# First cross attention: output products as three f32r terms, with copies and transposes moved

## The diff under test

The output product becomes three f32r terms, like the q product: ScalarE copies the weighed context out of PSUM as its high half, VectorE subtracts that for the low half, and the folded weights are cut in the same way at the start. The copy of the transposed probabilities goes from VectorE to ScalarE. On TensorE the transposes of k go behind the weighing. In the setup ScalarE makes the high halves of Wq, and the folding uses eight PSUM banks in place of two.

```diff
-            fold = w(H * D, "p (h n) -> p h n", h=H)
+            fold_hi = nc.alloc_sbuf_tensor_at("fold2_high", [P, H * D], F32R, ...)
+            fold_lo = nc.alloc_sbuf_tensor_at("fold2_low", [P, H * D], F32R, ...)
+            o_hi = nc.alloc_sbuf_tensor_at("o2_high", [P, 2 * T4], F32R, ...)
+            o_lo = nc.alloc_sbuf_tensor_at("o2_low", [P, 2 * T4], F32R, ...)
...
# TensorE
                 for h in range(H):
-                    if h >= 2:
-                        pe.wait_ge(fold_sb, h - 1)
-                    nc.tensor.matmul(bank[b_k + h % 2][:, 0:D], wvT2[:, h, :], wo2[:, h, :], start=True, stop=True).then_inc(folded, 1)
+                    if h >= 8:
+                        pe.wait_ge(fold_low, h - 7)
+                    nc.tensor.matmul(bank[h % 8][:, 0:D], wvT2[:, h, :], wo2[:, h, :], start=True, stop=True).then_inc(folded, 1)
...
                 def project_y(n, q):
-                    pe.wait_ge(o_sb, NQ * n + q + 1)
-                    for h in range(QUAD):
-                        m = nc.tensor.matmul(b_y[:, 0:D], oT[:, q % 2, h, :], fold[:, QUAD * q + h, :],
+                    pe.wait_ge(o_low, NQ * n + q + 1)
+                    terms = [(part, wt, h) for h in range(QUAD) for part, wt in ((o_hi, fold_hi), (o_hi, fold_lo), (o_lo, fold_hi))]
+                    for j, (part, wt, h) in enumerate(terms):
+                        m = nc.tensor.matmul(b_y[:, 0:D], part[:, q % 2, h, :], wt[:, QUAD * q + h, :],
...
                         run(3, project_y)
+                        run(2, weigh)
                         run(0, transpose_k)
-                        run(2, weigh)
# ScalarE
                 for h in range(H):
+                    if h % 4 == 0:
+                        nc.scalar.activation(wq_hi[:, :, cols], wq2[:, :, cols], ACT.Copy).then_inc(wq_high, 1)
                     act.wait_ge(folded, h + 1)
-                    nc.scalar.activation(fold[:, h, :], bank[b_k + h % 2][:, 0:D], ACT.Copy).then_inc(fold_sb, 1)
+                    nc.scalar.activation(fold_hi[:, h, :], bank[h % 8][:, 0:D], ACT.Copy).then_inc(fold_high, 1)
...
-                    nc.scalar.activation(oT[:, q % 2], bank_q[b_oT], ACT.Copy).then_inc(o_sb, 1)
+                    nc.scalar.activation(o_hi[:, q % 2], bank_q[b_oT], ACT.Copy).then_inc(o_high, 1)
+
+                def copy_pT(n, q):
+                    nc.scalar.activation(probT[:, q % 2], bank_q[b_pT], ACT.Copy).then_inc(pT_sb, 1)
...
+                        run(2, copy_pT)
                         run(0, copy_qT)
                         run(1, exps)
                         run(2, copy_oT)
# VectorE
-                for q in range(NQ):
-                    nc.vector.tensor_copy(wq_hi[:, :, cols], wq2[:, :, cols]).then_inc(wq_cut, 1)
-                for q in range(NQ):
-                    nc.vector.tensor_tensor(wq_lo[:, :, cols], wq2[:, :, cols], f32(wq_hi[:, :, cols]), ALU.subtract).then_inc(wq_cut, 1)
+                for h in range(H):
+                    if h % 4 == 0:
+                        nc.vector.tensor_tensor(wq_lo[:, :, cols], wq2[:, :, cols], f32(wq_hi[:, :, cols]), ALU.subtract).then_inc(wq_cut, 1)
+                    dve.wait_ge(fold_high, h + 1)
+                    nc.vector.tensor_tensor(fold_lo[:, h, :], bank[h % 8][:, 0:D], f32(fold_hi[:, h, :]), ALU.subtract).then_inc(fold_low, 1)
+
+                def low_o(n, q):
+                    wait_past(dve, o_used, NQ * n + q - 1)
+                    dve.wait_ge(o_high, NQ * n + q + 1)
+                    nc.vector.tensor_tensor(o_lo[:, q % 2], bank_q[b_oT], f32(o_hi[:, q % 2]), ALU.subtract).then_inc(o_low, 1)
...
-                def copy_pT(n, q):
-                    nc.vector.tensor_copy(probT[:, q % 2], bank_q[b_pT]).then_inc(pT_sb, 1)
...
+                        run(3, low_o)
                         run(0, sum_k)
                         run(0, mean_k)
                         run(0, sum_q)
                         run(1, maxima)
-                        run(2, copy_pT)
                         run(0, mean_q)
                         run(1, negate)
```

More of the change, by code:

```diff
@@ L851, in stage2 @@
             f32 = lambda v: v.bitcast(F32)
-            fold = w(H * D, "p (h n) -> p h n", h=H)
+            fold_hi = nc.alloc_sbuf_tensor_at("fold2_high", [P, H * D], F32R, offset=work_at + 4 * (NWQ + NHS))[:, :].rearrange("p (h n) -> p h n", h=H)
+            w(H * D)
+            fold_lo = nc.alloc_sbuf_tensor_at("fold2_low", [P, H * D], F32R, offset=even_at + 4 * (NWQ + H * DH + H * CD))[:, :].rearrange("p (h n) -> p h n", h=H)
+            o_hi = nc.alloc_sbuf_tensor_at("o2_high", [P, 2 * T4], F32R, offset=work_at + 4 * (NWQ + NHS + H * D))[:, :].rearrange("p (s h t) -> p s h t", s=2, h=QUAD)
+            w(2 * T4)
+            o_lo = nc.alloc_sbuf_tensor_at("o2_low", [P, 2 * T4], F32R, offset=even_at + 4 * (NWQ + H * DH))[:, :].rearrange("p (s h t) -> p s h t", s=2, h=QUAD)
             pair = lambda: w(2 * T4, "p (s h t) -> p s h t", s=2, h=QUAD)
-            k_tok, q_tok, kT, qT, prob, probT, oT = (pair() for _ in range(7))
+            k_tok, q_tok, kT, qT, prob, probT = (pair() for _ in range(6))
             ctx_sb = w(CD)
@@ L869, in stage2 @@
             QSTEPS = 12
-            folded, fold_sb, setup = sem("folded"), sem("fold_sb"), sem("setup")
+            folded, fold_high, fold_low, setup = sem("folded"), sem("fold_high"), sem("fold_low"), sem("setup")
             ctx_in, ctxT_in = sem("ctx_in"), sem("ctxT_in")
@@ L877, in stage2 @@
             z_inv, p_norm, pT_ps, pT_sb = sem("z_inv"), sem("p_norm"), sem("pT"), sem("pT_sb")
-            o_ps, o_sb, o_used = sem("o"), sem("o_sb"), sem("o_used")
+            o_ps, o_high, o_low, o_used = sem("o"), sem("o_high"), sem("o_low"), sem("o_used")
+            wq_high = sem("wq_high")
             qs = sem("quant_step")
@@ L897, in _ @@
                 for h in range(H):
-                    if h >= 2:
-                        pe.wait_ge(fold_sb, h - 1)
-                    nc.tensor.matmul(bank[b_k + h % 2][:, 0:D], wvT2[:, h, :], wo2[:, h, :], start=True, stop=True).then_inc(folded, 1)
-                pe.wait_ge(fold_sb, H)
-                pe.wait_ge(wq_cut, 2 * NQ)
+                    if h >= 8:
+                        pe.wait_ge(fold_low, h - 7)
+                    nc.tensor.matmul(bank[h % 8][:, 0:D], wvT2[:, h, :], wo2[:, h, :], start=True, stop=True).then_inc(folded, 1)
+                pe.wait_ge(fold_low, H)
+                pe.wait_ge(wq_high, NQ)
+                pe.wait_ge(wq_cut, NQ)
                 def project_k(n, q):
@@ L953, in weigh @@
                         pe.wait_ge(ctx_in, 16 * n + 16)
-                    pe.wait_ge(o_sb, NQ * n + q)
+                    pe.wait_ge(o_low, NQ * n + q)
                     pe.wait_ge(pT_sb, NQ * n + q + 1)
@@ L960, in project_y @@
                         pe.wait_ge(s.x_new, n)
-                    pe.wait_ge(o_sb, NQ * n + q + 1)
-                    for h in range(QUAD):
-                        m = nc.tensor.matmul(b_y[:, 0:D], oT[:, q % 2, h, :], fold[:, QUAD * q + h, :],
-                                             start=(q == 0 and h == 0), stop=(q == NQ - 1 and h == QUAD - 1))
+                    pe.wait_ge(o_low, NQ * n + q + 1)
+                    terms = [(part, wt, h) for h in range(QUAD) for part, wt in ((o_hi, fold_hi), (o_hi, fold_lo), (o_lo, fold_hi))]
+                    for j, (part, wt, h) in enumerate(terms):
+                        m = nc.tensor.matmul(b_y[:, 0:D], part[:, q % 2, h, :], wt[:, QUAD * q + h, :],
+                                             start=(q == 0 and j == 0), stop=(q == NQ - 1 and j == len(terms) - 1))
                     m.then_inc(o_used, 1)
@@ L984, in _ @@
             def _(act):
+                wait_weights(act, 2)
                 for h in range(H):
+                    if h % 4 == 0:
+                        cols = slice(h // 4 * T4, (h // 4 + 1) * T4)
+                        nc.scalar.activation(wq_hi[:, :, cols], wq2[:, :, cols], ACT.Copy).then_inc(wq_high, 1)
                     act.wait_ge(folded, h + 1)
-                    nc.scalar.activation(fold[:, h, :], bank[b_k + h % 2][:, 0:D], ACT.Copy).then_inc(fold_sb, 1)
+                    nc.scalar.activation(fold_hi[:, h, :], bank[h % 8][:, 0:D], ACT.Copy).then_inc(fold_high, 1)
                 act.wait_ge(setup, 1)
@@ L1021, in copy_oT @@
                     act.wait_ge(o_ps, NQ * n + q + 1)
-                    nc.scalar.activation(oT[:, q % 2], bank_q[b_oT], ACT.Copy).then_inc(o_sb, 1)
+                    nc.scalar.activation(o_hi[:, q % 2], bank_q[b_oT], ACT.Copy).then_inc(o_high, 1)
+                def copy_pT(n, q):
+                    wait_past(act, o_ps, NQ * n + q - 1)
+                    act.wait_ge(pT_ps, NQ * n + q + 1)
+                    nc.scalar.activation(probT[:, q % 2], bank_q[b_pT], ACT.Copy).then_inc(pT_sb, 1)
                 def body(i, on):
@@ L1042, in _ @@
```

(17 more changed lines are left out.)

## The program it belongs to

```python
q = rmsnorm((hidden_states @ Wq).reshape(B, Sq, H, D), gq)
k = rmsnorm((encoder_hidden_states @ Wk).reshape(B, Skv, H, D), gk)
v = (encoder_hidden_states @ Wv).reshape(B, Skv, H, D)
scores = jnp.einsum('bqhd,bkhd->bhqk', q, k) * scale
attn = jax.nn.softmax(scores, axis=-1)
out = jnp.einsum('bhqk,bkhd->bqhd', attn, v)
return out.reshape(B, Sq, H * D) @ Wo
```

## Where the time went without the edit

| what | value |
|---|---|
| median of 3 runs | 1490.19 us (1487.13 to 1490.35) |
| the profiled execution: time, span | 1492.05 us, 1490.2 us |
| busy over the span: PE, DVE, ACT, POOL | 1355.4, 1018.7, 764.8, 622.0 us |
| busy in the 70 us from 330 to 400: PE, DVE, ACT, POOL | 69.70, 56.21, 42.89, 42.93 us |
| granted TensorE clock from 330 to 400 | 1.00 |
| first and last output product of stage 2 (start) | 173.9, 619.8 us |

### One profiled run, no edit

The page is one execution under the profiler, slowest core; times in us unless marked ns, Lnnn a source line. Parts: engine busy times, 40 slices in busy tenths (PEclk is TensorE's granted clock), DMA queues, the critical chain, the costliest instruction groups (busy, mean ns, idle before and its releaser), DMA issues. The chain is left out here.

```text
span 1490.2 us, 27482 instructions
## 1 busy us (share of the span) xinstructions
PE 1355.4 (91%) x7730; PEld 1065.9 (72%) x7730; DVE 1018.7 (68%) x3476; ACT 764.8 (51%) x2221; POOL 622.0 (42%) x624
## 2 busy tenths in 40 slices
PE   5887899999999999799889998799999999988992
PEld 2665677777777777578757776678888888866882
DVE  4897578878887877658678887544546566565464
ACT  3343456666666666466367776455545555531230
POOL 4442556656666665244434444011212423323353
PEclk7999999999999999999889999899999999989996
DMA  7002000000000000290099000520000100002356
GB/s 262 18 0 89 2 7 6 4 4 6 4 4 5 5 4 6 73 312 5 9 350 331 31 2 1 146 87 1 15 1 3 35 8 15 15 16 72 111 162 212
DMA packets 57619, 90.82 MB, mean 61 GB/s; under 512 B 5408, under 2 KB 52000, under 8 KB 56096
## 3 DMA queue, kind: packets, MB, share of 16 engines
q1 hardware_dynamic: 53680, 79.06, 16.7%
q0 software_dynamic: 3840, 10.56, 2.0%
HBM read 76.95 MB, written 46.86 MB: 83 GB/s over the span
## 5 line engine op out<-in xcount | busy, mean ns | idle before, releaser
L1054 DVE CUSTOM_DVE_ANT_0 work<-work 128x128 f32<-128x128 f32 x512 | 133.9, 315 | 60.6 <-ACT work L997 48.3
L2113 POOL TENSOR_TENSOR arena_odd<-arena_odd,work 128x512 f32<-128x512 f32 x64 | 66.4, 1038 | 236.6 <-DVE work L2046 236.4
L1968 ACT ACTIVATE arena_odd<-arena_odd,work 128x128 f32<-128x128 f32 x256 | 99.6, 390 | 118.4 <-DVE work L2037 118.4
L1015 ACT ACTIVATE work<-bank,work 128x128 f32<-128x128 f32 x256 | 113.7, 454 | 54.4 <-DVE work L1094 54.4
L1905 PE MATMUL bank<-work,arena_odd 128*128 128x256 f32 x512 | 121.2, 379 | 1.4 <-ACT arena_odd L1975 1.4
L963 PE MATMUL bank<-work 128*128 128x256 f32 x512 | 121.2, 380 | 0.7 <-ACT work L1022 0.7
L922 PE MATMUL bank<-ident,work 128*128 128x128 f32 x768 | 106.2, 274 | 10.2 <-POOL work L1196 6.9
L2031 DVE TENSOR_TENSOR arena_odd<-bank,arena_odd 128x512 f32<-128x512 f32 x64 | 44.2, 691 | 94.9 <-PE bank L1881 92.9
L1905 PEld LDWEIGHTS bank<-work,arena_odd 128*128 128x128 f32 x512 | 96.4, 189 | 17.4 <-ACT arena_odd L1975 2.7
L1872 PE MATMUL bank<-h_parts,fold_qk_parts 128*128 128x512 f32 x384 | 104.0, 407 | 4.1 <-DVE h_parts L2016 4.1
L916 PE MATMUL bank<-wq_high_and_h 128*128 128x512 f32 x256 | 106.3, 496 | 0.0
(11 more groups left out here) (290 smaller groups left out, 3521.7 us busy)
## 6 DMA issues: line engine op xcount, KB each, us to landing
h_rows<-in_pad_rows SPq DMA_DIRECT2D x16, 2080.0 KB, 33.2
work<-h_rows SPq DMA_DIRECT2D x48, 130.0 KB, 2.4
x_resid<-in_x SPq DMA_DIRECT2D x4, 512.0 KB, 5.4
arena_even<-in_L_xattn_Wq SPq DMA_DIRECT2D x1, 2048.0 KB, 7.6
arena_even<-in_L_xattn_Wo SPq DMA_DIRECT2D x1, 2048.0 KB, 16.6
arena_odd<-in_L_ffn_w_gate_up SPq DMA_DIRECT2D x1, 2048.0 KB, 8.5
arena_odd<-in_wqT SPq DMA_DIRECT2D x1, 2048.0 KB, 8.2
arena_odd<-in_L_xattn_Wo SPq DMA_DIRECT2D x1, 2048.0 KB, 11.2
```

Source lines behind the costliest of these rows:

```text
L1015: a = nc.scalar.activation(prob[:, q % 2, h, :], bank[b_S][:, h * P:h * P + P], ACT.Exp, bias=nmx[:, g:g + 1], scale=rq[:, g:g + 1], accum ...
L1054: t = nc.vector.tensor_tensor_reduce(junk[:, h, :], v, v, 1.0, 0.0, ALU.mult, ALU.add, ssq[:, QUAD * q + h:QUAD * q + h + 1])
L1968: a = nc.scalar.activation(prob[:, u % 4, h, :], prob[:, u % 4, h, :], ACT.Exp, bias=nmx[:, u % 4, h:h + 1], accum_out=z[:, u % 4, h:h + 1])
```

## Forecast, written ahead of the run

TensorE was taken to set the pace: 19 us gained over 64 quads, less 4 for waits and 1 for setup, gives 14 us less, 1476 us. It named 1475 us, range 1465 to 1487.

## Measured

Run time stayed within half a per cent, down by 0.37%.

| what | before | after |
|---|---|---|
| median of 5 runs each | 1489.86 us | 1483.93 us (1482.40 to 1484.64) |
| ratio of the times, 95% interval | | 0.9963 (0.9952 to 0.9973) |
| the profiled execution: time, span | 1492.05, 1490.2 us | 1483.98, 1482.2 us |
| folding to the first k product | 11.05 us | 12.90 us |
| the first two batches (8 quads) | 58.59 us | 55.45 us |

A forecast was written before the change was run, and what follows sets the result against it.

The forecast's parts named there:

- The gain on TensorE: TensorE's quad: twelve f32r products replace eight records, 0.30 us less per quad, 19 us over 64 quads.
- The setup: Setup at the start: four ScalarE copies and sixteen subtractions replace four VectorE copies, about 1 us more, once.
- VectorE's load: VectorE per quad: loses a 0.68 us copy, gains a subtraction of like size, staying about 5.7 us within 6.74.
- the waits worked out from it: Quads that also carry quantisation and normalisation: new waits, 0.05 to 0.1 us a quad on average, 3 to 6 us.
- the later transposes as a small wait: TensorE's later k transposes leave VectorE less time before the next sums of squares; counted within 3 to 6 us of waits.
- The forecast's strongest case for a slower kernel: Loop of ScalarE's copy, VectorE's low halves and sums, and exponentials outlasts TensorE's quad: at 7.15 us a quad, 1497 us.

## Looking back

### Why the prediction was wrong: the path moved off TensorE

**The gain on TensorE was right.** The forecast took 0.30 us a quad off TensorE from the pace of other f32r products. Undisturbed quads went from 7.04 to 6.74 us. (Its sum gave 1476 us, 1 us above the time that it names.)

**The setup was under-sized.** It was put at 1 us more and took 1.85 us (11.05 to 12.90 us from the folding to the first k product); the granted clock from 135.5 to 140 us was 0.50 there and 0.62 before. In the four variants with 0.62 the same setup took 12.20 to 12.57 us, 1.2 to 1.5 more. The emptying of the pipeline, which the forecast left out, took 1.5 us more in the profiled execution. Most of that is a stretch at a granted clock of 0.50: at 1.00, with VectorE's low half of h moved and the rest alike, the emptying took 25.41 us against 25.19 before.

**The step that failed is VectorE's load and the waits worked out from it.** The forecast said that VectorE loses a copy and gains a subtraction of like size, so that its 5.7 us a quad stay and fit into 6.74, and allowed 0.05 to 0.1 us of new waits a quad. Measured, VectorE was busy 6.23 us a quad (49.85 in eight quads), and a batch takes 1.30 us over TensorE's own pace where it took 0.32 before: 0.24 us a quad more. The main cause: in the third and fourth quads of a batch, which carry the longer steps of the quantisation, a loop of VectorE and GpSimd takes 7.50 and 7.02 us from one scaling of k by GpSimd to the next (a turn), longer than TensorE's 6.74. The scaling of k, VectorE's work up to the scaling of the probabilities, that scaling (1.04 us), VectorE's sums of k, GpSimd's root (1.1 us) and the next scaling of k (1.04 us) follow one another. The forecast had no term for this loop: before the change the two turns were already 7.79 and 7.02 us, and a batch took 0.32 us more than TensorE's four quads of 7.04. Shortening only the VectorE work inside that loop by about 0.9 us in each of the two quads brought the turns to 6.84 and 6.89 us, the batch from 28.48 to 27.68 and the kernel to 1473.2 us. The four variants that changed nothing but an order, on VectorE or on TensorE, kept the turn of 7.49 us and took 1478.6 to 1484.1 us.

**Equal busy time was no sign of equal room.** VectorE's four-column addition and its sums of squares, which read SBUF, stood still beside GpSimd's scalings. The Trainium skill, "SBUF — State Buffer", section "Who interferes with whom", says that a VectorE instruction in a 2-port mode (tensor_scalar can enter one) contends with GpSimd for a shared pair of ports, and that whoever issues first has the pair for the whole instruction while the other fully blocks; an instruction with two SBUF inputs contends with a GpSimd instruction that reads SBUF. The trace agrees, with 0.84 us for an addition of four columns that ends 0.03 us after GpSimd's scaling. The copy that left VectorE read PSUM and had filled just that time: the addition behind it went from 0.16 to 0.84 us. With the copy put back on VectorE the addition took 0.25 us, VectorE's busy time stayed where it was (371.1 us of 425, against 371.5), and the kernel took 1485.7 us. And the new low half, which reads PSUM too, cost nothing in the two heavy quads: without it the kernel took 1485.3 us, as the sums behind it then stood still instead.

**The new order on TensorE cost part of the gain.** With k's transposes put back ahead of the weighing, the kernel took 1478.6 us (an interval that overlaps the changed kernel's) and a batch 28.07 in place of 28.48: the turn of the scaling of k from the second to the third quad is 6.75 us there and 7.18 in the changed kernel. In the latter VectorE's copy of k waits up to 1.23 us for the later transposes, and the inversion that starts GpSimd's scaling stands behind that copy. The turn also fell, to 6.83 us, when VectorE's normalisation of the rows went ahead of the quantisation and TensorE's order stayed, so the order seems to cost this only together with the late normalisation. The forecast had seen the later transposes as a small wait.

**The sum.** 64 quads at 0.30 us are 19 us; 0.98 us more lost per batch than before (1.30 against 0.32) takes about 13.7 back in the 14 batches after the pipeline has filled, and setup and emptying, clock included, 3.3. About 2 us are left; the traces of the two profiled executions have 2.8 for the stage. By them the other 3 of the 5.9 us between the medians lie in stages that were not changed. There part of the difference goes with the granted clock (0.90 against 1.00 around 1355 us), and what brings the rest stays open. The setup's cost was read from the traces and not tested by a run.

The forecast's strongest case for a slower kernel, a loop through ScalarE's copies and exponentials, named the right kind of limit and the wrong engine: with ScalarE's work untouched, less work on VectorE shortened the turns.

### What to carry to other kernels

When the busiest engine gets quicker by a few per cent, first measure the period of the next loop, turn by turn in the heaviest quads, from one start of an operation to its next: here it was 7.02 and 7.79 us already before the change, against a new TensorE pace of 6.74. Count VectorE's room as time beside GpSimd's SBUF work, not as busy share: here work that reads PSUM was free in that shadow, and taking it out bought nothing. If reordering only moves a wait to a neighbouring quad, the waits are symptoms; look for the interval that stays the same in every variant.

### What the runs showed of the hardware

A VectorE addition of four f32 columns in SBUF took 0.16 us alone and up to 0.85 us beside a GpSimd operation of 1.04 us, ending with it; the first sum of squares (two SBUF inputs) went from 0.28 to 0.73 us, ending 0.15 us after it. Not every VectorE operation on SBUF stood still: an addition of one column took 0.15 us also inside a scaling by GpSimd (369.55 to 369.70, the scaling from 369.42 to 370.46). Reads of PSUM by VectorE kept their time beside GpSimd: the new subtraction 0.69 us throughout (691 to 693 ns in 64 cases). f32r products of 256 columns follow one another every 0.12 us at a granted clock of 1.00 (2.4 GHz), also when two in a row have the same stationary half, and every 0.21 us at 0.50 (1.2 GHz).
